# Attention phase: four single search banks and one output bank a head, values multiplied eight units at a time, maxima split on GpSimd

## The diff under test

The search products get four banks in rotation, in place of three. The two output banks become one, and a unit is now one key tile by one of four query blocks over the whole head, so that a head has one output of 128 x 512, copied once by ScalarE (after unit 3 of the next head) and transposed once by TensorE, into a search bank of the same rotation; the turned maxima go through this rotation too. VectorE divides straight from PSUM, with one reciprocal and one product for each head; the sums of pairs are gone. Value products are issued for eight units (two key tiles) at a time, after every eighth unit. The four small instructions that split the maxima move from VectorE to GpSimd.

```diff
-    QUAD = 4
-    NV = NU // QUAD
-    ER = 3
-    MR = 3
-    EB, MB, OB = 0, ER, ER + MR
+    QUAD = QB
+    BATCH = 2
+    NV = NU // (QUAD * BATCH)
+    SLOTS, ER = 4, 3
+    MB, EB, OB = 0, SLOTS, SLOTS + ER
...
-    TURN = LAST + MR + 1
+    TURN = LAST + 4
...
-    FETCH = (NU // 2 + 2, 2)
+    FETCH, TURN_OUT = 3, 6
...
+    def slot_uses(j):
+        uses = []
+        for s in SR:
+            uses.append(f"mx{j}.{s}")
+            uses += [f"nmT{j}"] * (s == TURN) + [f"o{j}"] * (s == TURN_OUT)
+        return uses
...
         def scores(j, u):
-            half, kt, q = u // (NU // 2), u % (NU // 2) // 2, u % 2
-            q0 = half * HT * P + q * 512
+            kt, q = divmod(u, QB)
...
                 def values(v):
-                    half = v // (NV // 2)
-                    if v % (NV // 2) == 0:
-                        pe.wait_ge(dve_s.sem, out_done(half))
                     if v == 0:
+                        pe.wait_ge(act_s.sem, act_s.now(f"oc{j}", m))
                         pe.wait_ge(pool_s.sem, at(pool_s, "vh", m, j))
-                    for n in range(QUAD):
-                        kt = (QUAD * v + n) % (NU // 2) // 2
-                        ins = mm(ps[32 * n:32 * n + VW, OB + half, :], vh[:, j, kt, :], prob[:, v % RING, n, :],
-                                 start=(v % (NV // 2) == 0), stop=(v % (NV // 2) == NV // 2 - 1))
+                    for kt in range(v * BATCH, (v + 1) * BATCH):
+                        for q in range(QB):
+                            ins = mm(ps[32 * q:32 * q + VW, OB, :], vh[:, j, kt, :], prob[:, kt % RING, q, :],
+                                     start=(kt == 0), stop=(kt == NC - 1))
...
+                for s in SR:
...
+                    slot_free(f"mx{j}.{s}")
+                    search(h % HPT, t, slot_of(f"mx{j}.{s}")).then_inc(*pe_s.ends(f"mx{j}.{s}"))
+                    if s == TURN:
+                        slot_free(f"nmT{j}")
+                        turn_maxima(slot_of(f"nmT{j}")).then_inc(*pe_s.ends(f"mT{j}"))
+                    if s == TURN_OUT:
+                        slot_free(f"o{j}")
+                        pe.wait_ge(act_s.sem, act_s.now(f"oc{j}", m))
+                        turn_output(slot_of(f"o{j}")).then_inc(*pe_s.ends(f"oT{j}"))
...
+                    scores((j + n // NU) % HPT, n % NU).then_inc(*pe_s.ends(f"st{j}.{n}"))
+                    if s % 8 == 7:
+                        values(s // 8)
...
+        def sums(slot):
+            return v.reciprocal(rec[:], turned(slot)[:, :, :, DH])
+        def output(slot, head):
+            return v.tensor_tensor(keep["att"][:, bass.ds(head * NC + NC, NC), :].rearrange("p (q t) d -> p q t d", q=QB), turned(slot)[:, :, :, 0:DH],
+                                   rec[:].unsqueeze(3).broadcast_to((P, QB, QB, DH)), ALU.mult)
...
+        split = [lambda: p_.tensor_copy(nms[:, 0, :], nmT[:]),
+                 lambda: p_.tensor_tensor(nmr[:], nmT[:], nms[:, 0, :], ALU.subtract),
+                 lambda: p_.tensor_copy(nms[:, 1, :], nmr[:]),
+                 lambda: p_.tensor_tensor(nms[:, 2, :], nmr[:], nms[:, 1, :], ALU.subtract)]
```

More of the change, by code:

```diff
@@ L830, in attention_phase @@
 def attention_phase(nc, ctx, sb, sem, ps, c, keep):
-    NU = NC * QB
-    HT = NC // 2
-    QUAD = 4
-    NV = NU // QUAD
-    ER = 3
-    MR = 3
-    EB, MB, OB = 0, ER, ER + MR
+    NS = NC * QB
+    NU = NS
+    QUAD = QB
[3 more added lines that the diff above has]
+    MB, EB, OB = 0, SLOTS, SLOTS + ER
     AHEAD = 24
-    LAST = NU - 1 - AHEAD
-    TURN = LAST + MR + 1
+    LAST = NS - 1 - AHEAD
+    TURN = LAST + 4
     RING = 4
-    FETCH = (NU // 2 + 2, 2)
+    FETCH, TURN_OUT = 3, 6
     NTURN = NT // HPT
     qb, kb, qk_loaded = keep["qb"], keep["kb"], keep["qk_loaded"]
-    prob = sb("prob", [P, RING, QUAD, 512], F32)
+    prob = sb("prob", [P, RING, QB, 512], F32)
     vh = sb("vh", [P, HPT, NC, VW], F32)
@@ L866, in attention_phase @@
     nmr = sb("nmr", [NC, P], F32)
-    rec = sb("rec", [P, 2, HT], F32)
-    oq = sb("oq", [P, 2, 512], F32)
-    osum = sb("osum", [P, 2, HT, DH + 1], F32)
+    rec = sb("rec", [P, QB, QB], F32)
+    oq = sb("oq", [P, 512], F32)
     max_loaded = [sem(f"max_loaded{j}") for j in range(HPT)]
     max_stored, held = sem("max_stored"), sem("held")
[L873 to L881, removed]
@@ L883, in slot_before, with item, slot_of @@
-    def slot_before(j, u, ring):
+    JR, SR, UR = range(HPT), range(NS), range(NU)
+    def item(j, s):
+        return (j + 1, s + AHEAD) if s <= LAST else (j + 2, s - LAST - 1)
+    def slot_uses(j):
[4 more added lines that the diff above has]
+        return uses
+    USES = sum((slot_uses(j) for j in JR), [])
+    assert len(USES) % SLOTS == 0
+    def slot_of(use):
+        return USES.index(use) % SLOTS
@@ L885, in slot_before, with unit_before @@
+    def unit_before(j, u):
         here = j * NU + u
[L886 to L889, removed]
+        last = here - ER
+        if here < ER:
+            last = HPT * NU - 1 - (HPT * NU - 1 - here) % ER
+        return divmod(last, NU), here < ER
     def pe_names(j):
         names = []
[L893 to L900, removed]
@@ L901, in pe_names @@
-        return names
-    def output_names(j, half):
-        return [f"{n}{j}{half}" for n in ("sum", "rec", "o")]
+        for s in SR:
+            names.append(f"mx{j}.{s}")
+            names += [f"mT{j}"] * (s == TURN) + [f"oT{j}"] * (s == TURN_OUT)
+            names.append(f"st{j}.{s+ER}")
+            names += [f"av{j}.{s//8}"] * (s % 8 == 7)
+        return names
     def dve_names(j):
         names = []
[L908 to L916, removed]
+        for s in SR:
+            names.append(f"mx{j}.{s}")
+            names += [f"nmx{j}"] * (s == LAST) + [f"nmT{j}"] * (s == TURN) + [f"rec{j}", f"o{j}"] * (s == TURN_OUT)
@@ L922, in act_names @@
             names.append(f"e{j}.{u}")
-            names += [f"oc{j}{half}" for half in range(2) if u == FETCH[half]]
+            names += [f"oc{j}"] * (u == FETCH)
         return names
@@ L928, in attention_phase @@
     act_s = Steps(sem("act_b"), sum((act_names(j) for j in JR), []))
-    pool_s = Steps(sem("pool_b"), [f"vh{j}" for j in JR])
-    first = dict(pe=sem("first_pe"), dve=sem("first_dve"))
+    pool_s = Steps(sem("pool_b"), sum(([f"vh{j}"] + [f"m{k}{j}" for k in range(4)] for j in JR), []))
+    first = dict(pe=sem("first_pe"), dve=sem("first_dve"), pool=sem("first_pool"))
     last = dict(pe=sem("last_pe"), dve=sem("last_dve"), act=sem("last_act"))
@@ L949, in _ @@
     def _(sp):
-        sp.wait_ge(first["dve"], 6)
+        sp.wait_ge(first["pool"], 4)
         load_maxima(sp, 0, 16)
@@ L956, in _ @@
                 load_head(sp, keep, m * HPT + (j + 2), (j + 2) % HPT)
-                sp.wait_ge(dve_s.sem, at(dve_s, "m3", m, j))
+                sp.wait_ge(pool_s.sem, pool_s.now(f"m3{j}", m))
                 load_maxima(sp, (j + 1) % HPT, m * (16 * HPT) + 16 * (j + 2))
@@ L968, in search, with turn_maxima, turn_output @@
         def search(buf, t, slot):
-            f, blk = tile_block(t)
-            return mm(ps[:, MB + slot % MR, :], qb[buf][0:ROWS, f * P:(f + 1) * P],
+            f, blk = divmod(t, QB)
+            return mm(ps[:, MB + slot, :], qb[buf][0:ROWS, f * P:(f + 1) * P],
                       kb[buf][0:ROWS, blk * 512:(blk + 1) * 512], start=True, stop=True)
-        def turn_maxima():
-            return nc.tensor.transpose(ps[0:NC, OB, 0:P], nmx[:], c["ident"][:])
+        def turn_maxima(slot):
+            return nc.tensor.transpose(ps[0:NC, MB + slot, 0:P], nmx[:], c["ident"][:])
         def scores(j, u):
-            half, kt, q = u // (NU // 2), u % (NU // 2) // 2, u % 2
-            q0 = half * HT * P + q * 512
-            return mm(ps[:, EB + (j * NU + u) % ER, :], kb[j][0:KR, kt * P:(kt + 1) * P], qb[j][0:KR, q0:q0 + 512],
+            kt, q = divmod(u, QB)
+            return mm(ps[:, EB + (j * NU + u) % ER, :], kb[j][0:KR, kt * P:(kt + 1) * P], qb[j][0:KR, q * 512:(q + 1) * 512],
                       start=True, stop=True)
-        def turn_output(half):
+        def turn_output(slot):
             for t in range(4):
-                ins = nc.tensor.transpose(ps[:, OB + half, t * P:(t + 1) * P], oq[:, half, t * P:(t + 1) * P], c["ident"][:])
+                ins = nc.tensor.transpose(ps[:, MB + slot, t * P:(t + 1) * P], oq[:, t * P:(t + 1) * P], c["ident"][:])
             return ins
         pe.wait_ge(first["dve"], 1)
-        turn_maxima().then_inc(first["pe"], 1)
+        turn_maxima(3).then_inc(first["pe"], 1)
         for t in range(AHEAD):
-            if t >= MR:
-                pe.wait_ge(first["dve"], 6 + t - MR + 1)
-            search(1, t, t).then_inc(first["pe"], 1)
+            if t == 3:
+                pe.wait_ge(first["dve"], 2)
+            if t >= SLOTS:
+                pe.wait_ge(first["dve"], 2 + t - SLOTS + 1)
+            search(1, t, t % SLOTS).then_inc(first["pe"], 1)
         pe.wait_ge(max_loaded[0], 16)
```

(135 more changed lines are left out.)

## What the kernel has to compute

```python
qm = q.reshape(d_batch * NB_HEADS, q_len, d_head)      # 16 heads, 2048 positions, width 8
km = k.reshape(d_batch * NB_HEADS, q_len, d_head)
vm = v.reshape(d_batch * NB_HEADS, q_len, d_head)
att = jnp.einsum('nqd,nkd->nqk', qm, km)
att = jax.nn.softmax(att, axis=-1)
...
att_out = jnp.einsum('nqk,nkd->nqd', att + batch_pos, vm)
```

## Baseline

| what | before |
|---|---|
| times of the three runs | 1531.0, 1531.31, 1535.18 us |
| profiled execution, span | 1530.6 us |
| TensorE products busy | 1292.7 us (84%) |
| VectorE busy | 1010.0 us (66%) |
| ScalarE busy | 734.7 us (48%) |
| GpSimd busy | 180.6 us (12%) |
| row maxima (line 1088) | 1048 instructions, 663.1 us, mean 681 ns |
| exponentials (line 1071) | 1024 instructions, 534.4 us, mean 602 ns |
| search products (line 970) | 1048 instructions, 408.5 us |
| score products (line 980) | 1027 instructions, 395.2 us |
| value products (line 1015) | 2048 records, 277.0 us |

### Its profile

The page is one execution under the profiler, slowest core; times in us unless marked ns, Lnnn a source line. Parts: engine busy times, 40 slices in busy tenths (PEclk is TensorE's granted clock), DMA queues, the critical chain, the costliest instruction groups (busy, mean ns, idle before and its releaser), DMA issues. The chain is left out here.

```text
span 1530.6 us, 26187 instructions
## 1 busy us (share of the span) xinstructions
PE 1292.7 (84%) x7318; PEld 664.3 (43%) x7318; DVE 1010.0 (66%) x2059; ACT 734.7 (48%) x1376; POOL 180.6 (12%) x201
## 2 busy tenths in 40 slices
PE   2695895995885388889999999999999999999953
PEld 1583683783773177752333323333233332333332
DVE  4235335325334555567898878988799897998956
ACT  1331431421421111107777777777677776777710
POOL 0201201211211533320000000000000000000023
PEclk9796895885885688888999999999899999999976
DMA  5400100100100400001111011110011011110100
GB/s 104 57 2 0 49 0 0 49 0 0 49 0 0 48 4 0 0 1 16 18 18 13 6 18 18 17 14 5 18 17 17 8 11 18 17 17 6 13 4 28
DMA packets 74569, 26.12 MB, mean 17 GB/s; under 512 B 62067, under 2 KB 73763, under 8 KB 74454
## 3 DMA queue, kind: packets, MB, share of 16 engines
q1 hardware_dynamic: 74454, 24.75, 11.1%
HBM read 19.92 MB, written 4.81 MB: 16 GB/s over the span
## 5 line engine op out<-in xcount | busy, mean ns | idle before, releaser
L1088 DVE TENSOR_REDUCE mxp<-ps 128x1 f32<-128x512 f32 x1048 | 663.1, 681 | 98.8 <-PE ps L970 94.7
L1071 ACT ACTIVATE prob<-ps 128x512 f32<-128x512 f32 x1024 | 534.4, 602 | 198.9 <-PE ps L980 198.8
L970 PE MATMUL ps<-kb,qb 72*128 72x512 bf16 x1048 | 408.5, 390 | 9.9 <-issue 5.8
L980 PE MATMUL ps<-qb,kb 75*128 75x512 bf16 x1027 | 395.2, 385 | 3.0 <-ACT prob L1071 3.0
L1015 PE MATMUL ps<-prob,vh 128*32 128x512 f32 x2048 | 277.0, 613 | 0.0
L970 PEld LDWEIGHTS ps<-kb,qb 72*128 72x128 bf16 x1048 | 102.4, 98 | 349.2 <-DVE mxp L1088 229.6
L980 PEld LDWEIGHTS ps<-qb,kb 75*128 75x128 bf16 x1027 | 101.3, 99 | 83.1 <-ACT prob L1071 10.4
L695 ACT COPY lv<-ps 128x512 f32<-128x512 f32 x96 | 55.9, 585 | 96.4 <-PE ps L359 96.4
L1015 PEld LDWEIGHTS ps<-prob,vh 128*32 128x32 f32 x2048 | 40.5, 108 | 107.9 <-issue 101.1
L542 DVE TENSOR_TENSOR xs<-ps,xs 128x256 f32<-128x256 f32 x96 | 40.1, 423 | 65.3 <-PE ps L359 65.1
L1172 POOL COPY vh<-v_all 128x128 f32 x16 | 4.7, 293 | 589.8 <-PE ps L1015 574.3
(11 more groups left out here) (270 smaller groups left out, 1265.2 us busy)
## 6 DMA issues: line engine op xcount, KB each, us to landing
qb<-qk_parts SPq DMA_DIRECT2D x162, 32.0 KB
kb<-qk_parts SPq DMA_DIRECT2D x162, 32.0 KB
qk_parts<-qkparts SPq DMA_DIRECT2D x16, 192.0 KB, 2.8
bias<-rel_table SPq DMA_DIRECT2D x16, 120.0 KB
w1e<-in_ffn_w SPq DMA_DIRECT2D x8, 176.0 KB, 2.9
w3e<-in_ffn_w SPq DMA_DIRECT2D x8, 176.0 KB, 3.0
w2e<-in_ffn_w SPq DMA_DIRECT2D x8, 128.0 KB, 2.8
out<-out_res SPq DMA_DIRECT2D x4, 256.0 KB, 2.5
```

Of the source, the lines that this page charges most:

```text
L970: return mm(ps[:, MB + slot % MR, :], qb[buf][0:ROWS, f * P:(f + 1) * P], kb[buf][0:ROWS, blk * 512:(blk + 1) * 512], start=True, stop=True)
L980: return mm(ps[:, EB + (j * NU + u) % ER, :], kb[j][0:KR, kt * P:(kt + 1) * P], qb[j][0:KR, q0:q0 + 512], start=True, stop=True)
L1071: nc.scalar.activation(prob[:, u // QUAD % RING, u % QUAD, :], ps[:, EB + (j * NU + u) % ER, :], ACT.Exp).then_inc(*act_s.ends(f"e{j}.{u}"))
L1088: return v.tensor_reduce(mxp[:, h % 2, f, blk:blk + 1], ps[:, MB + slot % MR, :], AX.X, ALU.max)
```

## Expected

TensorE was taken to set the attention phase's pace. Grouping (2.0 us a head) and fewer transposes (0.6) were summed as 2.3 us for 16 heads, 37 us, giving 1494 us, range 1478 to 1514.

## Timing with the edit

Faster: a run takes 2.2% less time than it did.

The kernel after takes 1499.65 us (1499.51 to 1499.84, four runs), against 1533.24 us (1531.0 to 1536.26) for the kernel before. The ratio is 0.9778, with a 95% interval of 0.9763 to 0.9793: some 34 us less.

A forecast was written before the change was run, and what follows sets the result against it.

The forecast's parts named there:

- its way to the other side: Longer value bursts drain ScalarE's three banks and VectorE's four; TensorE waits 0.45 us per eight units: 1547 us; slower 0.07.
- the fourth bank carries VectorE through the burst: In a value burst of 1.9 us VectorE clears three search banks, so a fourth keeps it supplied.
- 2.0 us a head from the grouping: Attention phase, TensorE: eight units take 5.45 us in place of 5.70, saving 2.0 us a head.
- 0.6 us from four transposes fewer: TensorE's output transposes: four of eight go; 17.8 us for 14 heads is 1.27 a head, so 0.6 less.
- The baseline of a head, 47.3 us: Attention phase before: a head took 0.29 + 47.06 = 47.3 us; 44.7 to 45 expected after.
- VectorE's lighter load is off the path: VectorE loses split, pair sums and half the divisions, about 2 us a head; no direct gain, but eight maxima stay under 5.45.
- the restart at each turn of the loop stays: At each turn of the hardware loop: the restart was taken as unchanged, with no size given.

## Afterwards

### Why the prediction was right, and where its terms were off

The forecast was 1494 us, with 1478 to 1514 as the range, from 2.3 us saved in each of 16 heads. Measured were 1499.65 us, and 2.06 us in a straight head. The direction and the mechanism hold. That the sum came so close is in part luck: the two terms that the prediction gave, 2.0 us for the grouping and 0.6 for the transposes, make 2.6, of which its sum used 2.3; they measured 1.33 and 0.44, and 0.29 came from elsewhere.

**The main cause** is that TensorE works through a fixed order without slack, and pays for entering and leaving a burst of value products once for eight units in place of twice. Eight units went from 5.70 to 5.45 us in the trace, as forecast: 0.14 us less in the burst itself (1.86 for 2 x 1.00), and 0.11 less around the search and score products, which start 0.22 us apart and are followed once, in place of twice, by 0.31 us before the burst. Put back to four units, with all the rest of the change kept, the kernel took 1520.91 us, where the change with only its maxima split moved back to VectorE took 1500.57 on the same chip: 20 of the 34 us, or 1.33 us a head.

**It works only with the fourth search bank**, which comes from folding the two output banks into one. With three banks and all else of the change the kernel took 1564.28 us, slower than before. With the grouping alone put into the kernel before it took 1545.45 us against 1537.65. In both a group of eight takes 5.96 us, because VectorE runs dry 1.09 us in each burst and is late for TensorE's last search products. The prediction named this drain as its way to the other side, at 1547 us. With four banks VectorE is still idle 0.58 us in each burst, but no search product of a plain group starts late for it, so the step "the fourth bank carries VectorE through the burst" held there. The price it put on the failure, 0.45 us in eight units, came out as 5.96 - 5.45 = 0.51. The two together are one lever and not two gains. The Trainium skill, "PSUM — Partial Sum Buffer", section "Specifications (TRN2)", gives eight banks per partition. Both kernels use eight (search, score and output 3 + 3 + 2, then 4 + 3 + 1), so a fourth search bank had to be taken from another use.

**The step "2.0 us a head from the grouping" was too large**, since it took all eight groups for plain ones. With quads put back a head lost 1.33 us. The 8 x 0.24 us are there, but two groups of a head got dearer. The group with the output takes 6.25 us, 0.80 over a plain one, where the quad with one output exceeds its neighbours by 0.44: some 0.36 us more. The group with the turned maxima takes 5.80 us, 0.35 over, where the quad with them exceeds its neighbours by 0.11: 0.24 more. 1.94 - 0.36 - 0.24 is 1.34, and 1.33 is measured. The starts of TensorE's products, 0.22 us apart otherwise, show both. In the group with the output two score products start 0.30 and 0.04 us late, because ScalarE restarted after the burst with one exponential and then the copy. With the copy one unit earlier these two were on time, but a head got only 0.12 us shorter: the transposes and the product behind them then started 0.24 us late, which by the order of the program is a wait for the search bank that VectorE clears. In the group with the turned maxima two search products start 0.07 and 0.16 us late, waiting for VectorE, which has the row of negated maxima and a copy to do beside its eight reductions. So VectorE, which the prediction called off the path, is on it for a quarter of a microsecond in a head.

**The step "0.6 us from four transposes fewer" was too large.** It divided their busy time by their number, 0.16 us each. Done twice over, four of them lengthened a head by 0.44 us.

**The baseline of a head, 47.3 us, was one of the long ones.** The mean of straight heads is 46.82.

**The step "VectorE's lighter load is off the path" held for the split.** Back on VectorE, its 0.95 us a head left a straight head at 44.76 us and the kernel at 1500.57. It missed a smaller thing: with the grouping undone a head was still 0.73 us shorter than before, and the transposes are only 0.44 of it. In two quads of a head the kernel before had a search product that waited for VectorE, 0.09 and 0.07 us, and with the grouping undone on the new kernel these waits are gone; whether the pair sums and the split or the third bank made them wasn't separated. The last 0.1 us is the mean of the 0.33 us by which every third straight head of before is longer; its cause stays open.

**The step "the restart at each turn of the loop stays" hid 3 to 5 us of scatter.** Heads with a turn gained 4.9 us in three, against 6.2 at the rate of the straight ones, and single turns differ by more than that: over all traces they cost from 2.2 to 7.9 us.

### What to carry to other kernels

When the engine with the fixed order is the bound, look for what it pays at each change of kind of work, and group; but count first how many buffers each follower needs to live through the longer burst, and find them before grouping: here the same grouping was worth 20 us with four banks and cost 8 with three (17 by its straight heads). Do not count the saving of a group for the groups that hold something else: what hid in a follower's slack between short bursts shows after a long one. And measure a repeating stage by one instruction that stands in it once: its distances repeated to 0.02 us and settled differences that the time of the whole kernel hid.

### What the hardware showed that was not expected

At the turn of the hardware loop TensorE has a gap of some 2 us, and what follows differs from one turn to the next. Windows of 20 us around the second turn, first in the kernel after, then in the one with the transposes twice (busy us of PE, PEld, DVE, ACT, POOL; granted clock; DMA share, GB/s):

```profile
1060.00:1080.00 20.00, 18.27 (x83) 6.14 (x75) 11.48 (x20) 12.29 (x23) 0.00 (x0) 0.74 0.14 27
```

```profile
1060.00:1080.00 20.00, 17.75 (x106) 6.72 (x105) 14.45 (x26) 13.90 (x27) 0.00 (x0) 1.00 0.19 32
```

In the first the granted clock fell to 0.50, which is 1.2 GHz in place of 2.4, soon after the gap and stayed there for some ten us; the head took 7.2 us more than a straight one. In the second the clock stayed at 1.00, after a gap of 2.11 us that was even longer than the 1.73 of the first, and the head took 3.0 us more. Over the seven changed kernels of the table, turns with a mean clock of 0.83 in their 20 us cost 5.7 to 6.1 us, those at 0.74 cost 6.6 to 7.9, those at 1.00 cost 2.2 to 3.0. The Trainium skill, "TensorE: Matmul & The Clock Gate", section "What's actually happening", names the same two rates and says that the clock follows how busy TensorE has recently been. Here gaps of the same length led to either: after 2.11 us the clock fell in the kernel with three search banks and stayed up in the one with the transposes twice, after 1.82 us it fell with the copy one unit earlier, and after 1.84 us it stayed up in the kernel before with values every eight units. So the length of the gap alone doesn't tell which. Executions of one kernel differ too: four of the one with the copy earlier took 1499.22, 1495.95, 1494.10 and 1493.67 us at mean granted clocks of 0.876, 0.882, 0.886 and 0.888. Three turns at 7.2 us in place of 2.7 are 13.5 us, more than several of the differences studied here.
